# A gather shared between three queues: ScalarE fetches side rows in the maxima too, and in the sums each queue takes one group in 72

### Which function is being tuned?

```python
edge_index = jnp.stack([src, dst])
h = jnp.maximum(_layernorm(x, axis=-1), 0.0)
...
# _L0_gnn_ref: two rounds of means over incoming edges
msg_sum = jax.ops.segment_sum(x[src], dst, num_segments=N)
return msg_sum * inv_deg                      # L * neigh1 + (1 - L) * neigh2
...
# _L1_gnn_ref: two rounds of maxima over incoming edges
msg = x[src] @ W_msg + edge_attr @ W_edge
agg = jax.ops.segment_max(msg, dst, num_segments=x.shape[0])
agg = jnp.where(jnp.isneginf(agg), 0.0, agg)
return agg + x @ W_root + b                   # then leaky_relu
```

### Which lines change?

The plan of side groups is now given by round and by queue as (sweeps between two side groups, slot). In the sums both queues take one group in 72, five each in a round where it was six. In the maxima SyncE keeps one in 72, five a round, and ScalarE takes one in 120, three a round. ScalarE issues those rows inside its loop of copies: behind the copies of a group come the rows of one partition, or of two, so that the 128 partitions are spread over 112 groups. GpSimd skips these groups, and its landing semaphores are now shared by the rounds.

```diff
-SPAN = {0: 8, 1: 8, 2: 9, 3: 9}
-SEATS = {0: (2, 3), 1: (2, 3), 2: (0,), 3: (0,)}
+PLAN = {r: {0: (9, 2), 1: (9, 3)} for r in (0, 1)} | {r: {0: (9, 0), 1: (15, 4)} for r in (2, 3)}
...
+TURNS = 14 * RING
+SIDES = {r: {e: (SWEEPS - 1) // span for e, (span, _) in PLAN[r].items()} for r in PLAN}
+ASIDE = {r: {(b + 1) * PLAN[r][e][0] * RING + PLAN[r][e][1]: (e, b) for e in PLAN[r] for b in range(SIDES[r][e])} for r in PLAN}
...
         def side_rows(engine, r, e, b, p):
 
-            at = bass.ds(b * (SPAN[r] * RING * GRP) + (SPAN[r] * RING + SEATS[r][e]) * GRP, GRP)
+            span, seat = PLAN[r][e]
+            at = bass.ds(b * (span * RING * GRP) + (span * RING + seat) * GRP, GRP)
             for k, row in enumerate(numbers(engine.engine, src_sb[p:p + 1, at], N - 1)):
                 engine.dma_start(side[p:p + 1, e, k, 0:D], tables[r][bass.ds(row, 1), :]).then_inc(side_in[r, e][k % 2], 16)
...
-                def extract(i, n, b, aside):
+                def extract(i, n, b, upto):
 
                     for j in range(n):
                         g = i * RING + j
...
                         if after(g, 2):
                             windows(g - 2, j - 2)
+                        if b is not None:
+                            t = upto + j
+                            for p in range(min(t * P // TURNS, P), min((t + 1) * P // TURNS, P)):
+                                side_rows(act, r, 1, b, p)
...
-                    sweeps(act, r, extract)
+                    extract(0, RING, None, 0)
+                    span, seat = PLAN[r][1]
+                    with act.Fori(0, SIDES[r][1]) as b:
+                        act.wait_ge(rows_ps[r], b * (span * RING) + (seat + 1))
+                        for t in range(span):
+                            extract(b * span + (1 + t), RING, b, t * RING)
+                    with act.Fori(SIDES[r][1] * span + 1, SWEEPS - 1) as i:
+                        extract(i, RING, None, 0)
+                    extract(SWEEPS - 1, LAST, None, 0)
```

More of the change, by code:

```diff
@@ L51 @@
 W = GRP * P
-SIDES = {r: (SWEEPS - 1) // SPAN[r] for r in SPAN}
-ASIDE = {r: [(b + 1) * SPAN[r] * RING + seat for b in range(SIDES[r]) for seat in SEATS[r]] for r in SPAN}
+TURNS = 14 * RING
+SIDES = {r: {e: (SWEEPS - 1) // span for e, (span, _) in PLAN[r].items()} for r in PLAN}
+ASIDE = {r: {(b + 1) * PLAN[r][e][0] * RING + PLAN[r][e][1]: (e, b) for e in PLAN[r] for b in range(SIDES[r][e])} for r in PLAN}
 TILES = -(-N // P)
@@ L70 @@
 assert CHUNK * CHUNKS == TILES and CHUNKS % 2 == 0 and RING == 2 * UNIT and UNIT < LAST < RING
-assert min(SEATS[0]) >= 2 and all(g < GROUPS for r in ASIDE for g in ASIDE[r])
+assert min(seat for _, seat in PLAN[0].values()) >= 2 and all(g < GROUPS - 1 for r in ASIDE for g in ASIDE[r])
 assert 6 * COLS <= TILES * D and N < NPAD
@@ L221, in gnn @@
         ranked = sem("ranks_in_psum")
-        side_in = {(r, e): [sem(f"side_rows_landed_{r}_{e}_half{k}") for k in range(2)] for r in rounds for e in range(len(SEATS[r]))}
-        landed = {r: [sem(f"rows_landed_{r}_slot{k}") for k in range(RING)] for r in rounds}
+        side_in = {(r, e): [sem(f"side_rows_landed_{r}_{e}_half{k}") for k in range(2)] for r in rounds for e in PLAN[r]}
+        landed = [sem(f"rows_landed_slot{k}") for k in range(RING)]
         fe_in = sems("flags_and_edge_features_in", maxima, 2)
@@ L255, in chunk, with came, passed @@
             return buffer[:, bass.ds(q * (CHUNK * D), CHUNK * D)].rearrange("p (t d) -> p t d", t=CHUNK)
+        def came(r, slot):
+            return 16 * sum(min(COLS - g * GRP, GRP) for k in range(r) for g in range(slot, GROUPS, RING) if g not in ASIDE[k])
         def sweeps(engine, r, body):
-            body(0, RING, 0, False)
+            marked = sorted({g // RING for g in ASIDE[r]})
+            def passed(i):
+                return {seat: sum(g // RING < i and g % RING == seat for g in ASIDE[r]) for _, seat in PLAN[r].values()}
+            body(0, RING, passed(0), {})
             next_to = 1
[L261 to L265, removed]
+            for at in marked + [SWEEPS - 1]:
+                if next_to < at:
+                    with engine.Fori(next_to, at) as i:
+                        body(i, RING, passed(at), {})
+                if at >= next_to:
+                    body(at, RING if at < SWEEPS - 1 else LAST, passed(at), {g % RING: ASIDE[r][g] for g in ASIDE[r] if g // RING == at})
                 next_to = at + 1
[L267 to L270, removed]
         def side_rows(engine, r, e, b, p):
-            at = bass.ds(b * (SPAN[r] * RING * GRP) + (SPAN[r] * RING + SEATS[r][e]) * GRP, GRP)
+            span, seat = PLAN[r][e]
+            at = bass.ds(b * (span * RING * GRP) + (span * RING + seat) * GRP, GRP)
             for k, row in enumerate(numbers(engine.engine, src_sb[p:p + 1, at], N - 1)):
@@ L281, in side_sums @@
                 engine.wait_ge(tstored[r][s], 16 * (CHUNKS // 2))
-            with engine.Fori(0, SIDES[r]) as b:
-                engine.wait_ge(picked[r], b * (SPAN[r] * RING) + (SEATS[r][e] + 1))
+            span, seat = PLAN[r][e]
+            with engine.Fori(0, SIDES[r][e]) as b:
+                engine.wait_ge(picked[r], b * (span * RING) + (seat + 1))
                 for p in range(P):
@@ L347, in load_units @@
                     unit(0, u, UNIT)
-                units = 2 * SPAN[r]
-                with sp.Fori(0, SIDES[r]) as b:
-                    sp.wait_ge(rows_ps[r], b * (SPAN[r] * RING) + (SEATS[r][0] + 1))
+                span, seat = PLAN[r][0]
+                units = 2 * span
+                with sp.Fori(0, SIDES[r][0]) as b:
+                    sp.wait_ge(rows_ps[r], b * (span * RING) + (seat + 1))
                     for t in range(units):
-                        unit(b * SPAN[r] + (1 + t // 2), t % 2, UNIT)
+                        unit(b * span + (1 + t // 2), t % 2, UNIT)
                         for p in range(t * P // units, (t + 1) * P // units):
                             side_rows(sp, r, 0, b, p)
-                with sp.Fori(SIDES[r] * SPAN[r] + 1, SWEEPS - 1) as i:
+                with sp.Fori(SIDES[r][0] * span + 1, SWEEPS - 1) as i:
                     for u in range(2):
@@ L418, in _ @@
                                                 bass.IndirectOffsetOnAxis(src_sb[:, c:c + 1], 0)
-                                                ).then_inc(landed[r][g % RING], 16)
+                                                ).then_inc(landed[g % RING], 16)
                 pool.wait_ge(folded[r], COLS)
@@ L593, in _, with gathered @@
             for r in range(ROUNDS):
-                def gathered(i, j, b, aside):
-                    if aside and j in SEATS[r]:
-                        e = SEATS[r].index(j)
+                def gathered(i, j, seen, here):
+                    if j in here:
+                        e, b = here[j]
                         for k in range(2):
@@ L600, in gathered, with sum_windows @@
                         return side[:, e]
-                    seen = i - b if j in SEATS[r] else i
-                    pe.wait_ge(landed[r][j], seen * (16 * GRP) + 16 * GRP)
+                    pe.wait_ge(landed[j], (i - seen.get(j, 0)) * (16 * GRP) + (16 * GRP + came(r, j)))
                     return rows[:, j]
-                def sum_windows(i, n, b, aside):
+                def sum_windows(i, n, seen, here):
                     w = X if r == 0 else D
@@ L612, in sum_windows @@
                             pe.wait_ge(ids_ready, g + 1)
-                        got = gathered(i, j, b, aside)
+                        got = gathered(i, j, seen, here)
                         if after(g, 2):
@@ L626, in sum_windows, with rows_of @@
                                       start=(known(g) and g == 0), stop=last, skip_group_check=True).then_inc(counted, 1)
-                def rows_of(i, g, slot, b, aside):
+                def rows_of(i, g, slot, seen, here):
                     u, q = slot // UNIT, slot % UNIT
@@ L632, in rows_of @@
                         pe.wait_ge(fe_in[r][u], i * 32 + 32)
-                    got = gathered(i, slot, b, aside)
+                    got = gathered(i, slot, seen, here)
                     if after(g, 2):
@@ L663, in pick, with max_windows @@
                     m.then_inc(picked[r], 1)
-                def max_windows(i, n, b, aside):
+                def max_windows(i, n, seen, here):
                     for j in range(n):
                         g = i * RING + j
-                        rows_of(i, g, j, b, aside)
+                        rows_of(i, g, j, seen, here)
                         if after(g, 1):
@@ L862, in scan, with stage_ids, add_windows @@
                                            ALU.min, ALU.max).then_inc(scanned[r], 1)
-                def stage_ids(g, j, aside):
+                def stage_ids(g, j, here):
                     if after(g, RING):
                         dve.wait_ge(picked[0], g - (RING - 1))
```

(10 more changed lines are left out.)

### Where does the old version spend its time?

One profiled execution on the slowest core, in us unless ns is written; L12 is line 12 of the kernel. 1 busy time (PEld: TensorE's weight loads), 2 busy tenths in 40 slices (PEclk: granted clock), 3 DMA queues, 4 the chain that ended last, 5 costly groups with the idle time before them and its releaser, 6 DMA issues.

```text
span 8145.2 us, 159623 instructions
## 1 busy us (share of the span) xinstructions
PE 5058.4 (62%) x25651; PEld 3768.1 (46%) x25651; DVE 3311.7 (41%) x7071; ACT 1432.3 (18%) x4686; POOL 5976.4 (73%) x6403
## 2 busy tenths in 40 slices
PE   3444444444444444334578878787788787888777
PEld 2333333333333333323455555555566555655556
DVE  5444444444433333334433333333343333333335
ACT  1000000001000000000332333333242232333323
POOL 6777777775777777777567777777766777777777
PEclk6555555555555555555687878888887887788878
DMA  3111111111211111111133344434323433433343
GB/s 92 42 42 42 42 42 42 41 41 39 59 42 42 42 42 42 42 42 42 33 94 93 92 92 97 91 93 97 92 67 93 96 92 86 98 94 94 96 93 80
DMA packets 340727, 554.04 MB, mean 68 GB/s; under 512 B 216104, under 2 KB 216104, under 8 KB 315176
## 3 DMA queue, kind: packets, MB, share of 16 engines
q0 software_dynamic: 195840, 301.20, 16.2%
q1 hardware_dynamic: 131332, 243.87, 11.9%
q10 hardware_dynamic: 12836, 2.56, 0.2%
HBM read 522.27 MB, written 24.87 MB: 67 GB/s over the span
## 4 chain that ended last, share of the span: by engine, by line
ACTq 35%; POOL 27%; issue 18%; PE 10%; DMA 4%; SPq 3%; DVE 2%; ACT 1%; DVEq 0%; POOLq 0%
POOL rows L417 27%; ACTq L276 24%; ACTq L289 10%; PE ps L639 3%; PE ps L637 3%; DMA rows<-table,src_sb 3%; SPq L276 2%; PE ps L661 2%; SPq L289 1%; PE ps L650 1%; PE ps L723 1%; PE ps L736 0%; ACT arena L462 0%; PE ps L618 0%; DMA side<-table 0%
## 5 line engine op out<-in xcount | busy, mean ns | idle before, releaser
L417 POOL DMA_INDIRECT rows<-table,src_sb x6120 | 5781.5, 945 | 1964.2 <-issue 1847.4
L618 PE MATMUL ps<-arena,rows 128*98 128x128 f32 (+1 forms) x6064 | 1481.1, 423 | 1947.6 <-DMA rows<-table,src_sb 1102.6
L618 PEld LDWEIGHTS ps<-arena,rows 128*98 128x98 f32 (+1 forms) x6064 | 1233.5, 272 | 2216.8 <-DVE comp L845 1943.5
L860 DVE TENSOR_TENSOR_SCAN arena<-arena,ps 96x512 f32<-96x512 f32 x782 | 997.5, 1276 | 2435.4 <-PE ps L639 2425.6
L845 DVE TENSOR_TENSOR comp<-comp,ps 98x128 f32 (+1 forms) x3128 | 894.4, 286 | 2225.2 <-PE ps L618 1908.6
L637 PE MATMUL ps<-arena,we 32*96 32x512 f32 x1564 | 1022.5, 738 | 758.4 <-DMA rows<-table,src_sb 495.9
L639 PEld LDWEIGHTS ps<-ident,rows 128*96 128x96 f32 x6176 | 838.5, 190 | 736.8 <-issue 736.8
L828 DVE TENSOR_TENSOR arena<-ps,meta 128x512 f32<-128x512 f32 x1564 | 1050.7, 672 | 29.2 <-issue 25.3
L639 PE MATMUL ps<-ident,rows 128*96 128x128 f32 x6176 | 1031.4, 319 | 0.0
L487 ACT COPY comp<-ps 96x128 f32 x3128 | 818.9, 262 | 1078.5 <-PE ps L661 818.1
L661 PE MATMUL ps<-arena 128*96 128x128 f32 x6256 | 959.3, 304 | 1.7 <-ACT arena L478 1.7
(11 more groups left out here) (91 smaller groups left out, 1143.7 us busy)
## 6 DMA issues: line engine op xcount, KB each, us to landing
side<-table SPq DMA_DIRECT2D x11264, 0.4 KB
arena<-flags SPq DMA_DIRECT2D x194, 768.0 KB
side<-table ACTq DMA_DIRECT2D x6144, 0.4 KB
rows<-table,src_sb POOLq DMA_INDIRECT x6120, 2.4
arena<-in_eat SPq DMA_DIRECT2D x194, 256.0 KB
table<-arena SPq DMA_DIRECT2D x56, 336.0 KB, 2.7
out<-xs SPq DMA_DIRECT2D x13, 336.0 KB
xs<-in_x SPq DMA_DIRECT2D x6, 672.0 KB, 6.2
```

Of the source, the lines that this page charges most:

```text
L417: pool.indirect_dma_start(rows[:, g % RING, j, 0:D], None, tables[r][:, :], bass.IndirectOffsetOnAxis(src_sb[:, c:c + 1], 0)).then_inc(lan ...
L618: m = pe.matmul(ps[0:w, at + k * P:at + (k + 1) * P], got[:, k, 0:w], hot[:, j % HOTS, k, :], start=True, stop=True)
L860: dve.tensor_tensor_scan(run[:, slot % SCANS], fe[0:D, slot // UNIT, q * W:(q + 1) * W], ps[0:D, ROWS + slot % 2 * BANK:ROWS + slot % 2 * ...
```

### How long did it take before?

| | |
|---|---|
| time, median of 3 | 8153.03 us (8106.26 to 8156.7) |
| the profiled execution, its span | 8146.91 us, 8145.2 us |
| busy: PE, PEld, DVE | 62%, 46%, 41% |
| busy: ACT, POOL | 18%, 73% |
| granted TensorE clock, mean | 0.677 of full speed |
| chain that ended last, by engine | ACTq 35%, POOL 27%, issue 18%, PE 10%, DMA 4%, SPq 3% |
| line 417, gathers by GpSimd | 6120, 5781.5 us, 945 ns each |
| side rows by SPq, by ACTq | 11264, 6144 |

### What happened to the run time?

New time over old: 1.0052, so slower.

The changed kernel takes 8181.5 us, median of 21 runs (8156.6 to 8201.5); the kernel before, run beside it, takes 8145.3 us (8104.1 to 8156.7). The ratio is 1.0052, 95% interval 1.0040 to 1.0065: slower by half a per cent. The times of the kernel before fall in two groups, near 8108 and near 8150 us, and its trace is of the second; the changed kernel shows no such groups.

A forecast was written before the change was run, and what follows sets the result against it. The prediction took ScalarE's copies plus side rows to slow the maxima below GpSimd's pace. From 8153 us it took 35 for the sums and added 370 for the maxima: about 8490 us, range 8180 to 8700.

The forecast's parts named there:

- ScalarE's turn: In the maxima, copies plus side rows take 5.0 to 5.3 us a group on average; taken as 5.35 for 336 groups, 1800 us.
- The sums: In both sums, side groups moved forward, less two more groups gathered by GpSimd, save about 35 us together.
- ScalarE's tail: At a sum's end, ScalarE issues its last side row at 3979.7 us, after GpSimd's last gather at 3955.5: 24 us.
- GpSimd's three groups less in a maximum: In each maximum GpSimd drops three groups, saving 15 us, 30 us in all.
- the case that GpSimd still sets the pace: Whole kernel: were the savings in sums and maxima everything, the time would be 8090 us.
- The half-clock stretches and SyncE's waits: In the maxima, slow-clock TensorE and five 21 us waits for side rows are no longer absorbed; 100 us charged for waits.
- an allowance for the ring: In the maxima, the loss of 245 us each at worst is discounted to 185, as the ring still absorbs part.
- The strongest way to the other side: In the maxima, ScalarE takes under 4.5 us a group, so GpSimd still sets the pace: 8090 us; no separate chance given.

### Why was the prediction wrong in size?

The forecast was 8490 us, 337 us slower, with a range of 8180 to 8700. The time is 8181.5 us, 36 us slower by the medians, and within 1%, to which it had given one chance in five. It lies 1.5 us above the lower end of the range. The direction was right, the size was about nine times too large.

**The main cause of the outcome.** The side rows, which ScalarE's sequencer now fetches one by one between its copies, make ScalarE's turn in each group of a maximum 4.2 to 4.35 us, and about 7 us where rows of two partitions stand in one turn, where a group could be done in 3.28 us. TensorE, which needs ScalarE's copy, then does a group in 4.87 us on average over 40 groups against GpSimd's 5.0, and can no longer make good the five waits of about 21 us a maximum for SyncE's rows; the ring of eight slots that GpSimd gathers into fills up, and GpSimd, which sets the pace, stops for 62 us in the first maximum and 47 in the second. Both halves are needed. With SyncE's rows issued earlier the changed kernel took 8076.1 us; with ScalarE's rows left out, 8083.0 us; with five plain copies in their place, which hold ScalarE as long (4.24 us a turn) and issue no DMA, 8192.2 us. With four such copies (3.70 us a turn) it took 8083.9 us. Against that loss stand, between the two traces, 35 us gained in the sums and 30 us of gathers that GpSimd no longer does.

**The sums.** The prediction took 24 us of ScalarE's tail off each sum, added 10 us of gathers and rounded up to 35 us for both. Right beside the trace it was made from: the first maximum starts 35.4 us earlier, 19.8 us from the first sum and 15.6 from the second, and with the sums' change alone the kernel took 8108.1 us. But the kernel before takes one of two times, near 8108 or near 8150 us, and that trace is of the longer; beside the shorter the sums gain nothing.

**GpSimd's three groups less in a maximum.** The prediction took 15 us off each maximum, for the case that GpSimd still sets the pace. Right: with SyncE's rows issued earlier, and so without the stops, 8076.1 us stand against 8108.1 for the sums' change alone, 32 us for both.

**ScalarE's turn. This is the step that failed.** It added 2.46 us for a partition's rows, the pace of ScalarE's queue in a sum, to an estimated 2.2 to 2.5 us for ScalarE's own work, and got 4.6 to 4.9 us, 5.0 to 5.3 us with double turns: no faster than GpSimd. It then took 5.35 us. In the trace the own work is 0.48 + 0.23 + 1.37 = 2.08 us, as the register load runs beneath the first copy, and the rows take 2.25 us more, as the load of their indices begins before the last copy ends: 4.33 us, and 4.87 us a group with double turns and all else. The double turn was sized rightly, at 7 us. Half a microsecond a group, 5.35 against 4.87, lies between an engine that sets the pace and one that only has little slack. From 5.0 us up every group pays, and 336 groups at 5.35 us were to cost about 120 us a maximum; at 4.87 us no group pays by itself.

A smaller slip adds to it: the sum set 391 groups, 55 of them at 5.0 us, beside 1930 us in which GpSimd gathers only 386. About 25 of its 245 us a maximum are that difference and no loss.

**The half-clock stretches and SyncE's waits.** It held that the ring had absorbed them and no longer would. For SyncE's waits that was so: 103 us of waits in the first maximum, 62 us of stops. It charged them in full (100 us), and the half-clock stretches besides within the 5.35 us, and then took 60 us off the whole as an allowance for the ring. The granted clock was 0.79 to 0.84 in the stretches of the first maximum after, as before, and one stop of 4.7 us there follows two groups at half clock (matmuls of 2.02 us for 1.09). The ring still took up a part: eight groups of every 120 carry no side rows, and in those at about 5330 us TensorE ran at 3.28 us a group and caught up; the wait for SyncE's rows after that, at 5.53 ms, stopped GpSimd for only 4 us.

**The strongest way to the other side.** It named a turn under 4.5 us, "as loads run beneath copies", with 8090 us. The turn was under 4.5 us and the loads did run there, and yet 8090 us came only when SyncE's waits were taken away as well (8076.1 us). A turn shorter than GpSimd's pace is not enough; the slack has to make good the waits between two of them.

The Trainium skill, DMA: Bandwidth & Descriptors, section "Issuing engines are not separate DMA queues", says that starting DMAs from several engines saves only the sequencer's time to start them, "which is usually small relative to the DMA itself". The runs agree in so far as the traffic of a further queue made no difference: with no DMA of ScalarE in the maxima, but its turn held as long, the loss was the same. Here that time is not small beside the period of the loop: four rows of 0.4 KB take ScalarE's sequencer 2.25 us of a group's 5.0. How long one of these DMAs takes to land is not shown.

### What carries over to other kernels?

Work that fits under the pace-setter's period on an idle engine can still cost: compare the engine's new turn with the fastest that its neighbours need to catch up after a wait, and ask how long the longest wait upstream is and how often it comes. As an estimate, a wait w stays free only if w / (pace - turn) groups pass before the next one; until then the ring takes it up, as it did the first wait here. When side work is added to one engine, first look whether an old, absorbed wait elsewhere can be moved away: here shifting SyncE's rows was worth nothing before the change and 105 us after it.

### What did the runs show that was not expected?

Register loads whose values nothing used, put in place of ScalarE's rows, left no instruction in the trace, so they are no filler; chained copies of 128x384 are, at (4.24 - 3.70) = 0.54 us each.

The kernel before takes one of two times: of 30 runs of it, 14 lay between 8098.1 and 8115.6 us and 16 between 8141.0 and 8154.7. With SyncE's rows issued earlier and nothing else it kept both. With the change of the sums alone all eight runs lay between 8100.7 and 8110.9 us. So what the sums gain in the median is the distance from the upper group, and beside the lower one the change as a whole is slower by about 74 us. What makes the two groups, and whether it lies in the sums, stays open, as there is no trace of the lower one.
